# Folding the node weight of the first graph layer into the two output weights that follow it

### What does this kernel compute?

```python
node_proj = h @ Wf + bf                       # 512 -> 256
img_proj = img_feats @ Wi + bi
logits = (tanh(node_proj[:, None, :] + img_proj_n) @ Wa)[..., 0] + ba[0]
att = softmax(logits, axis=1)                 # 1536 x 36
img = einsum('nr,nrd->nd', att, img_n)        # img_n is 36 x 1024, the same for all nodes
h1 = h @ Wn + bn                              # Wn 512 x 512
neigh = segment_sum(h1[src], dst)             # 49152 edges
msg = neigh + img @ Wim + bim
out = relu(concatenate([msg, h1], axis=1) @ Wap + bap)    # Wap 1024 x 512
x = x + out
```

### Which lines change?

`Wn` is now handed over transposed, and TensorE multiplies it into both halves of `Wap` on chip (`folded`, 2 x 4 tiles of 4 matmuls, 512 columns); ScalarE writes the products over `wap_sb` (`fold_out`). `hT` is gone: `node_rows` and `message` take the transposed layer input `xT` in its place, with the folded weights. The bias `bn` is carried by two further rows: one more row in the context product, which grows from 4 matmuls to 8 (`ctx_T` against the upper half, `bn_rows` against the lower half of the unfolded `Wap`), and one more column of the attention table (`RA` from 37 to 38), which holds 1 and, in the new column, the number of edges into a node. The context product now stands behind the turned logits and behind the waits on `gnnw_in`, `wap_in` and `win_added`. The order changes too: on TensorE blocks 0 and 1 of `g0` come before the sums of counts, 2 and 3 before the turning of the attention; on VectorE the sum of the count table comes before the split of `img_out`. The low rows lie where `hT` lay. The load of the last expert's `w1` waits for the first folded half.

```diff
--- before.py
+++ after.py
@@ -43,6 +43,7 @@
...
+    FOLD_BANKS = ((7, 0, 2, 3), (2, 3, 4, 5))
...
@@ -90,7 +91,7 @@
 
         rows_hi = beneath("rows_hi", AN, NB * D)[:].rearrange("p (b d) -> p b d", b=NB)
         rows_lo = [beneath(f"rows_lo{k}", a, NB * D)[:].rearrange("p (b d) -> p b d", b=NB)
-                   for k, a in enumerate((AT, AH))]
+                   for k, a in enumerate((AH, AH))]
         cf_rest0 = beneath("cf_rest0", AW + DC * (PJ + D), NB * P)[:].rearrange("p (b n) -> p b n", b=NB)
         cf_rest1 = beneath("cf_rest1", AW + 9 * D, NB * P)[:].rearrange("p (b n) -> p b n", b=NB)
         arena = sb("arena", [P, 4 * NB * D + NE * DC * F])
@@ -101,7 +102,6 @@
...
-        hT = at(AH, NB * D).rearrange("p (c n) -> p c n", c=DC)
...
@@ -154,13 +154,13 @@
...
-        RA = R + 1
+        RA = R + 2
...
@@ -219,6 +219,7 @@
         img_bias = sb("img_bias", [P, PC, R])
         img_out = work[:, 4608:4608 + D]
         ctx_T = work[:, 5120:5120 + DC * RA].rearrange("p (m r) -> p m r", m=DC)
+        bn_rows = work[:, 5280:5280 + DC * RA].rearrange("p (m r) -> p m r", m=DC)
         stats = sb("stats", [P, NB, 6])
         mv = sb("mv", [P, NB, 2])
         var_e = sb("var_e", [P, NB])
@@ -436,7 +437,7 @@
...
-            sp.dma_start(img_out[R:RA, :], bap.rearrange("(o d) -> o d", o=1)).then_inc(gnnw_in, 16)
+            sp.dma_start(img_out[R:R + 1, :], bap.rearrange("(o d) -> o d", o=1)).then_inc(gnnw_in, 16)
...
@@ -454,7 +455,7 @@
             for g in range(XG):
                 sp.dma_start(x_sb[:, g * GB:(g + 1) * GB, :], xb_dram[:, g * GB:(g + 1) * GB, :]).then_inc(
                     x_again[g], 16)
-            sp.wait_ge(h1_ps, DC * NJ)
+            sp.wait_ge(fold_ps, 1)
             sp.dma_start(w1v[:, NE - 1:NE], w1d[:, NE - 1:NE]).then_inc(w1_in, 16)
 
 
@@ -728,11 +729,6 @@
                 pe.wait_ge(pass_out, NB // 2)
 
 
-            pe.wait_ge(wap_in, 16)
-            pe.wait_ge(img_ctx_ready, 2)
-            for k in range(DC):
-                last = mm(ps[0:RA, 6, :], ctx_T[:, k, :], wap_sb[:, k, :], start=(k == 0), stop=(k == DC - 1))
-            last.then_inc(img_out_ps, 1)
             pe.wait_ge(logits_sb, 2)
             for h in range(2):
                 for c in range(NQ // P):
@@ -741,22 +737,45 @@
 
 
             pe.wait_ge(gnnw_in, 64)
-
+            pe.wait_ge(wap_in, 16)
+            pe.wait_ge(img_ctx_ready, 2)
             pe.wait_ge(win_added, EG)
-            for t in range(DC * NJ):
-                j, m = t // DC, t % DC
-                if t >= 4:
-                    pe.wait_ge(h1_sb, t - 3)
-                for k in range(DC):
-                    last = mm(ps[:, 2 + t % 4, :], wn_sb[:, k, m * P:(m + 1) * P], xT[:, k, j * 512:(j + 1) * 512],
-                              start=(k == 0), stop=(k == DC - 1))
-                last.then_inc(h1_ps, 1)
-
+            for k in range(2 * DC):
+                last = mm(ps[0:RA, 6, :], ctx_T[:, k, :] if k < DC else bn_rows[:, k - DC, :], wap_sb[:, k, :],
+                          start=(k == 0), stop=(k == 2 * DC - 1))
+            last.then_inc(img_out_ps, 1)
+
+            def folded(half, banks):
+                for m in range(DC):
+                    if half == 0 and banks[m] == 0:
+                        pe.wait_ge(att_shift, 1)
+                    if half == 0 and banks[m] >= 2 and banks[m] < 6:
+                        pe.wait_ge(fold_sb, banks[m] - 1)
+                    for k in range(DC):
+                        last = mm(ps[:, banks[m], :], wn_sb[:, k, m * P:(m + 1) * P], wap_sb[:, half * DC + k, :],
+                                  start=(k == 0), stop=(k == DC - 1))
+                last.then_inc(fold_ps, 1)
+
+            folded(1, FOLD_BANKS[1])
+            folded(0, FOLD_BANKS[0])
+
+            def node_rows(b0, b1):
+                for b in range(b0, b1):
+                    pe.wait_ge(fold_sb, 2 * DC)
+                    if b >= 4:
+                        pe.wait_ge(lo_ready, b - 3)
+                    for k in range(DC):
+                        last = mm(ps[:, 2 + b % 4, :], xT[:, k, b * P:(b + 1) * P], wap_sb[:, k, :], start=(k == 0),
+                                  stop=(k == DC - 1))
+                    last.then_inc(g0_ps, 1)
+
+            node_rows(0, 2)
             pe.wait_ge(over_flag, 1)
             mm(ps[:, 1, 0:1], ones_bf[:], over_bf[:], start=True, stop=True)
             for d in range(NB):
                 last = mm(ps[:, 1, 16 + d:17 + d], into[:, d * P:(d + 1) * P], one_f[:, 0:1], start=True, stop=True)
             last.then_inc(over_ps, 1)
+            node_rows(2, 4)
             pe.wait_ge(att_ready, 1)
             pe.wait_ge(img_out_ready, 1)
             for j in range(NJ):
@@ -764,18 +783,7 @@
                     pe.wait_ge(att_lo, j - 1)
                 bank = ps[0:RA, 6 + (TR_ATT + j) % 2, :]
                 turn(TR_ATT + j, [(bank[:, i * P:(i + 1) * P], att_all[:, j * JB + i, :]) for i in range(JB)])
-
-
-            for b in range(NB):
-                pe.wait_ge(h1_sb, DC * (b // JB + 1))
-                if b < 4:
-                    pe.wait_ge(h1_sb, DC * (NJ - 1) + b + 1)
-                else:
-                    pe.wait_ge(lo_ready, b - 3)
-                for k in range(DC):
-                    last = mm(ps[:, 2 + b % 4, :], hT[:, k, b * P:(b + 1) * P], wap_sb[:, k, :], start=(k == 0),
-                              stop=(k == DC - 1))
-                last.then_inc(g0_ps, 1)
+            node_rows(4, NB)
 
             pe.wait_ge(over_ready, 1)
             n_over = pe.value_load(over[0:1, 0:1], min_val=0, max_val=P)
@@ -788,7 +796,7 @@
                 for k in range(2):
                     mm(bank, attT[0:RU + RA, d * P:(d + 1) * P], img_r[0:RU + RA, k, :], start=(k == 0), stop=False)
                 for k in range(DC):
-                    mm(bank, hT[:, k, d * P:(d + 1) * P], wap_sb[:, DC + k, :], start=False, stop=False)
+                    mm(bank, xT[:, k, d * P:(d + 1) * P], wap_sb[:, DC + k, :], start=False, stop=False)
                 pe.wait_ge(cf_ready, d + 1)
                 for b in range(NB):
                     if b == NB - 1:
@@ -1104,19 +1112,15 @@
             for h in range(2):
                 evac(logits_T[:, h, :], ps[:, h, 0:NQ]).then_inc(logits_sb, 1)
 
-            def h1_tile(t):
-                j, m = t // DC, t % DC
-                act.wait_ge(h1_ps, t + 1)
-                nc.scalar.activation(hT[:, m, j * 512:(j + 1) * 512], ps[:, 2 + t % 4, :], ACT.Identity,
-                                     bias=bn_sb[:, m:m + 1]).then_inc(h1_sb, 1)
-
-            act.wait_ge(gnnw_in, 64)
-            for t in range(DC):
-                h1_tile(t)
+            def fold_out(half):
+                act.wait_ge(fold_ps, 2 - half)
+                for m in range(DC):
+                    evac(wap_sb[:, half * DC + m, :], ps[:, FOLD_BANKS[half][m], :]).then_inc(fold_sb, 1)
+
             act.wait_ge(att_shift, 1)
             nc.scalar.activation(att, att, ACT.Exp).then_inc(att_exp, 1)
-            for t in range(DC, DC * NJ):
-                h1_tile(t)
+            fold_out(1)
+            fold_out(0)
 
             def count_tile(d):
                 if d >= 2:
@@ -1127,14 +1131,18 @@
             act.wait_ge(img_out_ps, 1)
             count_tile(0)
             count_tile(1)
+            def high_rows(b0, b1):
+                for b in range(b0, b1):
+                    act.wait_ge(g0_ps, b + 1)
+                    evac(rows_hi[:, b, :], ps[:, 2 + b % 4, :]).then_inc(hi_ready, 1)
+
+            high_rows(0, 4)
             for j in range(NJ):
                 t = TR_ATT + j
                 act.wait_ge(tr_ps, t + 1)
                 act.wait_ge(pads_zero, 2)
                 evac(attT[0:RA, j * 512:(j + 1) * 512], ps[0:RA, 6 + t % 2, :]).then_inc(tr_sb, 1)
-            for b in range(NB):
-                act.wait_ge(g0_ps, b + 1)
-                evac(rows_hi[:, b, :], ps[:, 2 + b % 4, :]).then_inc(hi_ready, 1)
+            high_rows(4, NB)
 
             def norm_group(g0, g1):
                 act.wait_ge(scales_ready, XG + [a for a, _ in GROUPS].index(g0) + 1)
@@ -1422,6 +1430,10 @@
             window_turn(0, ahead=True)
             window_turn(1, ahead=True)
             dve.wait_ge(bim_in, 16)
+            dve.wait_ge(gnnw_in, 64)
+            link(v.memset(bn_rows, 0.0))
+            v.tensor_copy(bn_rows[:, :, R], bn_sb[:])
+            v.tensor_copy(ctx_T[:, :, R + 1], bn_sb[:])
             v.tensor_copy(ctx_T[:, :, R], bim_sb[:]).then_inc(img_ctx_ready, 1)
             with dve.Fori(2, R // 3 - 1) as i:
                 window_turn(i)
@@ -1471,6 +1483,13 @@
             link(v.tensor_reduce(att_red, att, AX_X, ALU.max))
             v.tensor_tensor(att, att, att_red.unsqueeze(2).to_broadcast([P, NB, R]),
                             ALU.subtract).then_inc(att_shift, 1)
+            dve.wait_ge(counts_ready, 1)
```

(44 more changed lines are left out.)

### What does the profiler show before the change?

The page is one execution under the profiler, slowest core; times in us unless marked ns, Lnnn a source line. Parts: engine busy times, 40 slices in busy tenths (PEclk is TensorE's granted clock), DMA queues, the critical chain, the costliest instruction groups (busy, mean ns, idle before and its releaser), DMA issues.

```text
span 759.2 us, 11018 instructions
## 1 busy us (share of the span) xinstructions
PE 674.4 (89%) x3274; PEld 396.7 (52%) x3275; DVE 499.8 (66%) x1227; ACT 309.4 (41%) x420; POOL 147.5 (19%) x139
## 2 busy tenths in 40 slices
PE   4999999999999999999986899999933999999980
PEld 4554433333454456676653666666712445666650
DVE  5878899997971222332358388888866752577886
ACT  3469998971231112322322445555412452232211
POOL 6000000001000000000002388788647400000000
PEclk9999999999999999999995899999975999999995
DMA  9300120004000000000029843333336600000102
GB/s 319 130 1 2 39 73 1 2 1 168 0 28 1 0 1 28 29 28 28 29 89 327 332 122 114 125 124 115 107 126 194 234 1 1 1 1 1 56 0 111
DMA packets 29583, 58.66 MB, mean 77 GB/s; under 512 B 3585, under 2 KB 9601, under 8 KB 29282
## 3 DMA queue, kind: packets, MB, share of 16 engines
q1 hardware_dynamic: 23410, 40.49, 14.9%
q0 software_dynamic: 4400, 14.42, 6.4%
q10 hardware_dynamic: 1728, 3.15, 1.1%
HBM read 43.63 MB, written 14.42 MB: 76 GB/s over the span
## 4 chain that ended last, share of the span: by engine, by line
issue 38%; PE 35%; DVE 19%; DVEq 3%; DMA 2%; ACT 1%; POOL 0%; SPq 0%; POOLq 0%; ACTq 0%
PE ps L969 6%; PE ps L983 5%; PE ps L681 5%; PE ps L625 5%; DVE e_mv L1658 4%; PE ps L1001 4%; PE ps L1000 4%; DVE work L1644 3%; DVE e_stats L1646 3%; PE ps L639 3%; DVEq L1384 2%; PE ps L592 2%; DVE counts L1389 1%; PE ps L689 1%; DMA arena<-in_wi_dram 1%
## 5 line engine op out<-in xcount | busy, mean ns | idle before, releaser
L1086 ACT ACTIVATE arena<-arena,img_bias 128x1536 f32<-128x1536 f32 x70 | 105.5, 1568 | 6.6 <-PE ps L681 6.1
L1024 ACT ACTIVATE work_r<-counts 128x1536 fp32r<-128x1536 uint16 x24 | 35.5, 1483 | 119.9 <-PE ps L805 62.0
L918 PEld LDWEIGHTS ps<-work,arena 128*128 128x128 f32 x496 | 59.3, 196 | 29.5 <-issue 25.0
L625 PE MATMUL ps<-arena 128*128 128x288 bf16 x384 | 64.8, 291 | 6.9 <-DVE counts L1389 4.8
L918 PE MATMUL ps<-work,arena 128*128 128x128 f32 x496 | 63.8, 283 | 7.8 <-issue 6.8
L1378 DVE TENSOR_TENSOR arena<-arena,win 128x2304 bf16<-128x2304 int16 x48 | 64.9, 1353 | 0.0
L681 PE MATMUL ps<-arena,work 128*32 128x384 f32 x576 | 61.4, 498 | 0.3 <-DVE counts L1389 0.3
L804 PE MATMUL ps<-rows_hi,work_r 128*128 128x512 f32 x144 | 61.0, 424 | 0.0
L625 PEld LDWEIGHTS ps<-arena 128*128 128x128 bf16 x384 | 32.4, 101 | 54.3 <-issue 33.5
L1000 PE MATMUL ps<-rows_hi,work_r 128*128 128x512 f32 x144 | 60.5, 420 | 0.0
L928 PE MATMUL ps<-arena,work 128*128 x124 | 58.4, 594 | 0.0
(11 more groups left out here) (251 smaller groups left out, 1146.4 us busy)
## 6 DMA issues: line engine op xcount, KB each, us to landing
expert_rows_dram<-work SPq DMA_DIRECT2D x31, 256.0 KB, 2.0
arena<-in_x_dram SPq DMA_DIRECT2D x6, 1024.0 KB, 8.1
arena<-in_w_dram SPq DMA_DIRECT2D x1, 4096.0 KB, 20.8
tokens_dram<-arena ACTq DMA_DIRECT2D x12, 256.0 KB, 2.1
out_dram<-arena SPq DMA_DIRECT2D x3, 1024.0 KB, 4.3
arena<-in_wim_dram SPq DMA_DIRECT2D x1, 2048.0 KB, 12.8
arena<-in_wap_dram SPq DMA_DIRECT2D x1, 2048.0 KB, 8.4
arena<-in_w_dram SPq DMA_DIRECT2D x1, 2048.0 KB, 9.1
```

Source lines behind the costliest of these rows:

```text
L625: last = mm(ps[:, g % 2 if g < 2 * EI else 2 + g % 4, 0:WW], oh_lo[pair % 4][:, a, :, c], oh_win[pair % 4][:, a, :, c], start=(q % GC == 0 ...
L918: last = mm(ps[:, b, c * P:(c + 1) * P], w1_now[b][:, k * F + c * P:k * F + (c + 1) * P], xsT[:, b, k, :], start=(k == 0), stop=(k == DC - 1))
L1086: nc.scalar.activation(tanh_t[u][:, m, :], node_proj[:, m, :], ACT.Tanh, bias=img_bias[:, m, bass.ds(r, 1)]).then_inc(tanh_sb, 1)
```

### How fast was the old version?

| what | value |
| --- | --- |
| time, median of 3 (lowest to highest) | 762.62 us (760.28 to 762.96) |
| the profiled execution: its time, its span | 761.0 us, 759.2 us |
| busy: PE / PEld / DVE / ACT / POOL | 674.4 / 396.7 / 499.8 / 309.4 / 147.5 us |
| mean granted TensorE clock | 0.953 |

### What happened to the run time?

The kernel now needs 0.64% less time.

The changed kernel took 756.55 us (median of 10 runs, 752.39 to 760.33), the kernel before 761.23 us in the 10 runs that belong to the comparison (760.28 to 762.96). The ratio is 0.9936, 95% interval 0.9922 to 0.995: faster by 4.7 us, 0.64% (0.50 to 0.78%). The profiled execution took 755.95 us, its span is 754.1 us against 759.2, its mean granted clock 0.948 against 0.953.

A forecast was written before the change was run, and what follows sets the result against it. TensorE was taken to set the pace from 178 to 269 us: 41.3 - 27.5 - 6.9 + 1.7 - 2.6 - 0.2 = 5.8 us, less 1.3 for the clock, 4.3 in the time; from 762.6 to 758.3 us, range 755.0 to 762.0.

The forecast's parts named there:

- The matmuls: TensorE, 178 to 269 us: 48 node-product matmuls (41.3 us) removed, 32 of folding (27.5 us) added, context product doubled to 8 (6.9 us).
- The place of the context product: Context product moves behind the turned logits, beginning at about 179.2 us where the node product began at about 180.9: 1.7 us gained.
- The stop ahead of the node rows: TensorE idle about 2.6 us while ScalarE empties four tiles of the second folded half, 0.55 to 0.60 us each.
- The second dip of the clock: Another half-clock stretch behind the new stop, like the one behind the turning of the attention, costing about 1.3 us more.
- everything behind the stage moves with it: Everything behind 269 us depends on this stage and moves with its gain: 4.5 us net, 4.3 us in the time.
- the forecast sum ahead of the dip: Stage gain from matmuls, context product's place, stop and 0.2 us for later turning, before the clock's share: 5.8 us.
- The most likely class: Whole kernel faster by over 0.5%, chance 0.54, against 0.41 for within 0.5% and 0.05 for slower.
- VectorE's sum "gives nothing by itself": VectorE's 31.8 us sum starts about 3 us earlier and ends near 216, ahead of its user, so no gain by itself.
- a slow end: Half clock lasts through first node rows and small matmuls, waits cost 4 us more, a later stage dips: 764 us.

### Why was the prediction right in its time, and in which steps it was wrong?

**The main cause.** The change took 4.7 us off 761.2 because TensorE, which sets the pace between 179 and 269 us, has 12 float32 matmuls less to do there (48 for the node product before; 32 for folding and 4 more in the context product after, at 0.86 us each, 10.3 us), and because the node rows of the first two blocks now cover VectorE's sum of the count table. Neither half does it alone. The folding with the old order took 764.95 us, 0.43% more than before, TensorE waiting 9.1 us for that sum; the old kernel with 12 matmuls left out took 762.36 us, with 8.5 us of the same wait; the new order with all the old matmuls took 760.83 us, no measurable change. In the first of these the sum also began 2.2 us later, behind the longer context product; in the second nothing but the 12 matmuls differs. At the start of the first message matmul, against the kernel before: folding alone 2.6 us later, order alone 1.5 us earlier, both together 6.0 us earlier. Of the 10.3 us of matmuls saved, 2.15 went into the new stop ahead of the node rows and 1.4 into TensorE's two waits ahead of the context product (1.1 and 0.25 us); the last 0.8 us between these terms and the 6.0 was not broken down.

**The matmuls: right.** Forecast for TensorE's added work were 27.5 us of folding and 6.9 us of context product in place of 41.3. They took 27.73 and 7.03 us, in place of 41.2 (180.92 to 222.12 us). One matmul takes 0.86 us: 94 passes in 40 us, two passes each. The Trainium skill's page "FP8 and Floating Point Precision", section "TensorE Precision Notes", says that a true float32 matmul goes through the array in four passes; the records show two for each matmul, 0.43 us apart. By the Trainium skill's page "TensorE: Matmul & The Clock Gate", section "Back-to-back issue gap", the isolated gap of one pass is N / 2.4 + 2.5 ns, so 216 ns for 512 columns and an estimated 0.86 us for four, and the trace agrees. The 131 ns that the same section gives for a sustained stream of 512 columns would make 0.52 us, an estimate that the trace does not bear out; the measured 0.86 decides.

**The place of the context product: right.** It was forecast to begin at 179.2 us, 1.7 us ahead of the old start of the node product, and began at 178.88, 2.0 us ahead, held 1.1 us by the last addition to the counts. Put back in its old place, ahead of the turned logits, it brought the first message matmul forward by 1.4 us.

**The stop ahead of the node rows: right in kind, a little too large.** Forecast 2.6 us, measured 2.15, since ScalarE emptied four tiles in 2.06 us (0.52 each, not 0.55 to 0.60). With the half that the node rows need folded first there is no stop, and the kernel took 753.57 us.

**The second dip of the clock: wrong.** The prediction took 1.3 us off for a stretch at half clock behind the new stop, beside the one already there. The changed kernel has one such stretch, from 225.8 to 229.2 us, behind the sums of counts, and so had the kernel before, from 226.9 to 230.3, behind the turning of the attention; the clock was 1.00 from 213 to 225, right through the stop and behind it. The one dip changed its place and not its length, so the stage paid nothing more for the clock. With the stop stretched to 4.97 us (ScalarE did two tiles of counts first) the dip began in the last microsecond of the stop, and there was none behind the sums. In the kernel with all the old matmuls and the new order TensorE did the same sums between the same blocks of node rows with no dip at all. So dips cannot be added up one for each gap. What decides between these cases was not settled. The Trainium skill's page "TensorE: Matmul & The Clock Gate", section "What's actually happening", says that the point at which the clock rises varies by 500 ns either way from run to run. The traces show more than a shift of that size: behind nearly one and the same sequence a dip of 3.4 us is there in three kernels and missing in two, one of which (the one with the longer stop) had its dip earlier, at the stop. No kernel was profiled twice, so whether the same kernel would also show both is not shown.

**That everything behind the stage moves with it: wrong by 0.9 us.** The stage, up to the first message matmul, gained 6.0 us (269.9 to 263.9), 0.2 more than the forecast sum ahead of the dip, and the span 5.1. The 96 passes with which the second graph layer begins were busy 44.9 us in place of 44.1: they begin 6.1 us earlier, while the half clock left over from the experts ends only 4.5 us earlier. How much of them it covers does not follow from an earlier start alone: in six variants the same passes were busy 44.5 to 45.1 us, 45.1 also in two that began them later than the kernel before did. The total came out near the forecast (4.7 measured, 4.3 said) by luck, because these two errors nearly cancel: 1.3 us taken off for a dip that was not there, and 0.9 us lost in a place that was not looked at. The forecast of 758.3 us was also counted from 762.6, the median of three runs; in the ten runs beside the changed kernel the kernel before took 761.2, which is 1.4 of the 1.7 us between 758.3 and the measured 756.6. The most likely class, faster by over 0.5%, came true by a narrow margin: 0.64%, 95% interval 0.50 to 0.78%.

**VectorE's sum "gives nothing by itself": true, and read too lightly.** The prediction gave the earlier sum no gain, and the trace bears that out: moved back to 187.3 us, with the context product ahead of it, it still came in time. But the prediction gave the two blocks of node rows ahead of the sums no part at all, and for a slow end it looked only to the clock. The real danger was another: without node rows ahead of the sums, the saved matmuls turn into waiting. The trace of the kernel before shows it already, with VectorE's flag (the end of that sum's work, which TensorE's sums of counts wait for) ready at 220.5 us and used by TensorE at 222.1, right behind the node product: only 1.6 us of slack, so of any time saved on TensorE ahead of the sums no more than that could pay in the old order. Even that did not pay with 12 matmuls left out: the clock fell in the 8.5 us wait, and the sums of counts took 5.26 us in place of 2.82.

### What carries over to other kernels?

Before counting saved matmuls as saved time, look at when the other engine's result that they were hiding is ready: the slack between the two is all that the saving can bring, unless other work can be moved into the gap. When a result is written back tile by tile and the next stage needs all of it, compute the part needed first and let the rest cover the write-back; here that alone was worth 2.4 us of the stage. Terms for the clock should be taken as a range in a sum, not added gap by gap.

### What did the runs show of the hardware that was not expected?

The half clock is not tied to a particular gap. Behind nearly the same sequence (7.0 to 8.6 us of node rows, 2.82 us of one-column sums, node rows again) the granted clock fell to 0.50 for 3.4 us in the changed kernel, in the one with the needed half folded first and in the one with the context product in its old place; it stayed at 1.00 in the kernel with the new order alone and in the one with the longer stop. A gap of 2.15 us passed without a dip; each gap of 4.97, 8.5 and 9.1 us had one, which began before the gap was over; with the longer two the clock stood at 0.50 for about 13.6 us, with the one of 4.97 us for 3.4. The changed kernel also spreads wider than the one before: 752.39 us at a mean clock of 0.952 to 760.33 at 0.942 over ten runs, 8 us, where the kernel before spread over 3. The slowest has the lowest clock and the fastest the highest, but this does not make the clock the cause, and where in the kernel the clock differs between those runs was not seen, since only one execution was profiled.

VectorE's sum of the count table, 18,432 unsigned 16-bit values for each partition read across the rows of the table, took 31.7 to 31.8 us in every kernel, 1.72 ns for a value, whatever TensorE and ScalarE did beside it.
